# Writing out every period of a software-pipelined decoder kernel instead of looping over them

### Which function is being tuned?

```
x = x + attn0(norm(x))         # l0a: 16 heads of 16, rotary, causal mask, biases
x = x + xattn0(norm(x), ctx)   # l0x: one head of 256, no output projection
x = x + experts(norm(x))       # l0f: 8 experts, the best one of each row, times its gate
x = x + attn1(norm(x))         # l1a: 16 heads, a causal window of 64
x = x + xattn1(norm(x), ctx)   # l1x: 16 heads, RMS norm of q and k, rotary by positions
x = x + ffn1(norm(x))          # l1f: weights and activations rounded to 8-bit steps,
                               #      whole-tensor maxima, silu(gate) * up, then down
```

### What was edited?

`pipeline` becomes a plain Python loop over all periods, which writes each of them out on every engine. Period numbers are then constants everywhere, in waits and in addresses; the order of the operations on each engine stays. All 21 calls of `pipeline` are affected; the loops that load the context (on SP) are not.

```diff
 def pipeline(eng, body, depth, turn=2, count=B):
-    last = count + depth - 1
-    head = 1 + turn if turn > 2 else 2 * turn
-    steady = (count - head) // turn * turn
-    for t in range(head):
-        body(t, t % turn, lambda s, t=t: 0 <= t - s < count)
-    with eng.Fori(head, head + steady - turn + 1, turn) as t:
-        for i in range(turn):
-            body(t + i, (head + i) % turn, lambda s: True)
-    for t in range(head + steady, last):
+    for t in range(count + depth - 1):
         body(t, t % turn, lambda s, t=t: 0 <= t - s < count)
```

### What does the profiler show before the change?

One profiled execution on the slowest core, in us unless ns is written; L12 is line 12 of the kernel. 1 busy time (PEld: TensorE's weight loads), 2 busy tenths in 40 slices (PEclk: granted clock), 3 DMA queues, 4 the chain that ended last, 5 costly groups with the idle time before them and its releaser, 6 DMA issues. The chain is left out here.

```text
span 1711.5 us, 45661 instructions
## 1 busy us (share of the span) xinstructions
PE 1464.5 (86%) x16654; PEld 1100.0 (64%) x16654; DVE 1127.2 (66%) x2829; ACT 674.2 (39%) x1590; POOL 534.1 (31%) x652
## 2 busy tenths in 40 slices
PE   2899999997998999997999999985999999822866
PEld 1677777765996777775777777754777777611323
DVE  4777777763776888885444444434776777757987
ACT  0344444432332111111444444432555555533844
POOL 2333323350111111110000000006888888714007
PEclk9999999998999999998999999997999999975987
DMA  7000000000110000000000000000000000010002
GB/s 261 2 2 0 0 0 0 0 2 16 34 31 19 1 0 0 0 0 1 2 1 0 0 0 0 2 2 16 15 12 12 15 12 13 8 51 0 1 7 92
DMA packets 31919, 26.98 MB, mean 16 GB/s; under 512 B 3033, under 2 KB 30177, under 8 KB 31585
## 3 DMA queue, kind: packets, MB, share of 16 engines
q1 hardware_dynamic: 30528, 25.64, 4.6%
q10 hardware_dynamic: 1312, 0.29, 0.1%
HBM read 21.73 MB, written 4.19 MB: 15 GB/s over the span
## 5 line engine op out<-in xcount | busy, mean ns | idle before, releaser
L605 POOL TENSOR_TENSOR l1x_rms<-l1x_sum_sq,minus_half 128x32 f32<-128x32 f32 x32 | 185.1, 5785 | 2.5
L928 DVE SCALAR_TENSOR_TENSOR x_all<-l0f_pair,l0f_weight,x_all 128x256 f32 (+1 forms) x256 | 123.2, 481 | 34.1 <-PE l0f_pair L894 27.0
L501 DVE TENSOR_TENSOR x_all<-l1a_o_bank,x_all 128x256 f32 (+1 forms) x32 | 13.6, 425 | 138.4 <-PE l1a_o_bank L368 138.4
L122 POOL TENSOR_TENSOR l1a_var_eps<-l1a_mean_var,eps 128x1 f32<-128x1 f32 x32 | 6.1, 191 | 315.1 <-DVE l1a_mean_var L116 315.1
L509 ACT ACTIVATE l1a_probs_t<-l1a_scores 128x512 f32<-128x512 f32 x128 | 73.7, 616 | 65.6 <-PE l1a_scores L334 65.6
L509 ACT ACTIVATE l0a_probs_t<-l0a_scores 128x512 f32<-128x512 f32 x128 | 73.7, 617 | 65.1 <-PE l0a_scores L334 65.1
L589 POOL TENSOR_TENSOR l0a_by_sin<-l0a_qk,tables 128x256 f32<-128x256 f32 x64 | 58.3, 930 | 128.0 <-DVE l0a_qk L441 128.0
L417 DVE TENSOR_REDUCE l0a_neg_max<-l0a_scores 128x4 f32<-128x512 f32 x128 | 79.4, 682 | 28.1 <-PE l0a_scores L303 28.1
L417 DVE TENSOR_REDUCE l1a_neg_max<-l1a_scores 128x4 f32<-128x512 f32 x128 | 79.4, 683 | 25.1 <-PE l1a_scores L303 24.8
L894 PE MATMUL l0f_pair<-experts_high,l0f_xn_high 128*128 128x512 f32 x256 | 89.7, 431 | 0.0
L417 DVE TENSOR_REDUCE l1x_neg_max<-l1x_scores 128x4 f32<-128x512 f32 x128 | 79.5, 683 | 8.6 <-PE l1x_scores L296 8.1
(11 more groups left out here) (330 smaller groups left out, 4008.8 us busy)
## 6 DMA issues: line engine op xcount, KB each, us to landing
l0x_c_t<-in_ctx_t SPq DMA_DIRECT2D x32, 128.0 KB, 2.1
l1x_c_t<-in_ctx_t SPq DMA_DIRECT2D x32, 128.0 KB, 2.1
out<-x_all SPq DMA_DIRECT2D x8, 512.0 KB, 2.9
x_all<-in_x SPq DMA_DIRECT2D x1, 3584.0 KB, 13.1
L_experts_sb<-in_L_experts SPq DMA_DIRECT2D x1, 2048.0 KB, 12.1
L_attn_w_in_sb<-in_L_attn_w_in SPq DMA_DIRECT2D x2, 768.0 KB, 9.3
L_xattn_w_in_sb<-in_L_xattn_w_in SPq DMA_DIRECT2D x2, 768.0 KB, 14.6
l1f_down_raw<-in_w_down SPq DMA_DIRECT2D x1, 704.0 KB, 6.8
```

The costliest lines, as they stand in the source:

```text
L122: pool.tensor_tensor(n.var_eps[:, par, :], n.mean_var[:, par, 1:2], k.eps[:, 0:1], ALU.add).then_inc(n.eps_added, 1)
L501: dve.tensor_tensor(seq(x, b), out_p, seq(x, b), ALU.add).then_inc(x_done, 1)
L605: pool.tensor_tensor(rms[:], sum_sq[:], k.minus_half[:, 0:2 * H], ALU.pow).then_inc(rms_done, 1)
L928: dve.scalar_tensor_tensor(seq(x, b), pair_banks[e // 2][:, e % 2 * D:(e % 2 + 1) * D], weight[:, par, e:e + 1], seq(x, b), ALU.mult, ALU. ...
```

### How fast was the old version?

| what | us |
|---|---|
| median time, 3 runs | 1713.88 |
| the profiled execution's own time | 1714.25 |
| its span, on which the profile's shares are taken | 1711.5 |
| PE busy | 1464.5 |
| DVE busy | 1127.2 |
| ACT busy | 674.2 |
| POOL busy | 534.1 |
| instruction-fetch queues, q8 and q14 | 79 packets, 1.05 MB |

### What was predicted before the run?

The prediction took the matrix engine to set the pace in l0a to l1a, a DVE and POOL chain in l1x, and DVE in l1f. It summed 1713.9 + 5 - 1 - 1.5 to about 1716 us, range 1709 to 1723.

### Faster or slower?

Change in run time: +0.19%.

| | before | after |
|---|---|---|
| median, 15 runs each | 1717.23 | 1719.31 |
| lowest to highest | 1710.80 to 1718.31 | 1717.19 to 1721.35 |
| profiled execution: own time, span | 1714.25, 1711.5 | 1720.78, 1719.0 |

The medians lie 2.1 us apart. The ratio of after to before, which is not the quotient of these two medians, is 1.0019, that is 3.3 us, with a 95% interval of 1.0012 to 1.0027: slower, but by little. In a later comparison it was 1.0029 (1.0012 to 1.0045), and the medians were 5.0 us apart. The kernel before was run anew beside each group of experiments, so its median differs between them (1712.05 to 1717.23 us), and each ratio is to the one run beside it. The two profiled executions lie 7.5 us apart in span, more than the medians do; where these 7.5 us sit is read first.

What follows compares the result with a forecast made beforehand.

Steps and rivals of the forecast that it cites:

- Four parts unchanged: l0a, l0x, l0f and l1a, some 1,130 us: register instructions and branch hide behind matrix work, so they give nothing back.
- Five microseconds more in l1x: In l1x, written-out periods take 10.43 us against 10.21 looped; 24 more of them cost 24 x 0.22, about 5 us.
- One microsecond less in the norms of l1f: In l1f, a norm period takes 1.27 us looped against 1.21 written out, some 1 us less over 20 looped ones.
- 1.5 us less in the down projection: In l1f, two units of the down projection take 13.80 us looped against 12.22 written out, some 1.5 us less.
- The sum: Whole kernel: 1713.9 + 5 - 1 - 1.5, about 1716 us; chances 0.14 faster, 0.50 within 0.2%, 0.36 slower.

### Why was the prediction right, and what it did not see?

**The main cause.** Writing the periods out made the kernel 2 to 5 us slower (ratio 1.0019, interval 1.0012 to 1.0027; 1.0029, 1.0012 to 1.0045, in a later comparison). The cause is a collision in cross-attention l1x, between two multiplications of the rotary step: POOL's sine product and DVE's cosine product. In the loop the two mostly started within 0.01 us of each other, and in 19 of 24 periods DVE was ahead or level and took its usual 0.69 us. Written out, POOL starts 0.07 to 0.08 us ahead in almost every period. Both read all their inputs from SBUF, the on-chip memory; DVE's product then takes 1.20 us instead of 0.69, and 24 periods take 250.26 us instead of 245.10. That the collision makes the 1.20 us is shown from three sides. A 0.19 us pause on POOL in the written-out kernel put DVE first again, brought its product back to 0.69 us, and gave 1704.79 us, where the kernel before, run beside it, took 1715.89. A 0.16 us pause on DVE in the looped kernel made POOL first, its product 1.26 us long, and gave 1722.93 us, where the kernel before, run beside it, took 1712.05. Reading one input of the cosine product from PSUM, the matmul's own memory, left POOL first and still brought DVE back to 0.69 us, and the kernel to 1701 to 1704 us. Why POOL comes first is read from the trace and not tested alone: in the loop two register instructions of 0.05 us each stood ahead of POOL's product and one ahead of DVE's, and written out there are none.

**Four parts unchanged: right.** The prediction said that the matrix-bound parts, l0a to l1a, would gain nothing. The first norm of l1x starts at 1163.1 us after and at 1163.0 before; over all profiles of this study this time differs by up to 3.8 us with or without loops, so a gain or loss of a microsecond would not be seen.

**Five microseconds more in l1x: right, with its mechanism.** It took the written-out period at the end of the old kernel (10.43 us) for all 24, and all 24 came out at 10.43. It said that DVE "seems to be held up" by POOL's early start; the runs make that a fact. What it did not see is that the looped kernel pays as well, and that its 0.22 us a period is a difference of two larger terms. With the cosine product reading PSUM, the 24 looped periods take 241.20 us (10.05 each) and the written-out ones 238.10 (9.92). With these as the times without a collision, it costs 245.10 - 241.20 = 3.9 us looped and 250.26 - 238.10 = 12.2 us written out, the loop itself costs 3.1 us, and 12.2 - 3.9 - 3.1 = 5.2 us is the net loss.

**One microsecond less in the norms of l1f: right.** They take 47.7 us instead of 48.7, with each statistics instruction as long as before, which fits register time on DVE's path. All six kernels that write the norms out take 47.7 us there, and all eight that loop over them 48.7 to 49.3.

**1.5 us less in the down projection: wrong.** The prediction took two units in the loop at 13.80 us and two written out at 12.22 for the price of register time. The stage takes 59.5 us before and 60.6 after; over the profiles of 14 executions it lies between 58.8 and 61.6 us, and the written-out ones are not the shorter. The written-out kernel with the pause on POOL shows it best, since there both pairs are written out. Its timeline, DVE's scaling at the start of units 2, 4 and 6:

```profile
1656.23 2.40 DVE L1419 TENSOR_SCALAR l1f_hidden<-l1f_hidden,l1f_act_inverse 128x2560 f32<-128x2560 f32 x2
...
1668.45 2.69 DVE L1419 TENSOR_SCALAR l1f_hidden<-l1f_hidden,l1f_act_inverse 128x2560 f32<-128x2560 f32 x2
...
1682.05 2.40 DVE L1419 TENSOR_SCALAR l1f_hidden<-l1f_hidden,l1f_act_inverse 128x2560 f32<-128x2560 f32 x2
```

The pairs take 12.22 and 13.60 us. So 1.38 of the supposed 1.58 us is there without any loop, and some 0.2 us is left for register time. The unchanged kernel says the same: its pair that is written out took 12.22 us in the profile before, and up to 13.31 in others. Most of the 1.38 goes with PE's clock while it works on the unit before: the activity of that kernel in the stretch ahead of each of the two later starts (window, length, busy time and count of PE, PEld, DVE, ACT and POOL, granted clock, DMA share, GB/s) is

```profile
1663.07:1668.45 5.38, 5.01 (x24) 2.47 (x24) 4.65 (x8) 2.86 (x2) 5.38 (x6) 0.68 0.11 39
1675.58:1682.05 6.47, 6.47 (x27) 3.08 (x28) 4.65 (x9) 2.86 (x2) 5.85 (x6) 0.50 0.24 80
```

At a granted clock of 0.50 throughout (1.2 GHz) the stretch takes 6.47 us, and with part of it at 2.4 GHz (0.68) 5.38. The old kernel shows the same pair of stretches, 5.39 us at 0.68 and 6.58 at 0.50. The clock differs from execution to execution; in the profile after, the four groups of 48 matmuls of this stage take 8.57 to 11.11 us. That the clock is what lengthens the pair is read from these stretches; no run changes the clock alone.

Two periods of a stage whose clock moves are no measure of a loop's cost; the norms, where DVE sets the pace, were.

**Code fetching: no cost that shows.** A longer program has to be fetched, which could have made the kernel slower. The packets rose from 79 to 198, and the first 1,163 us, where four parts run, grew by 0.1 us. With the cosine product reading PSUM, the written-out kernel, for all its packets, took 1700.96 us against 1703.61 looped.

**The sum.** Measured by profiles it is +5.4 in l1x, +1.9 in its drain, -1.0 in the norms, +1.1 in the down projection and +0.1 ahead of them: 7.5 us between two executions, where the medians differ by 2.1 and, in the later comparison, 5.0. The prediction's change of +2.5 us (5 - 1 - 1.5) holds a term that did not come, the 1.5 us of the down projection; without it the change is +4, also between the two measurements. So the good size of the sum is in part luck. Its 1716 us lies 3.3 below the measured 1719.31 because it starts from 1713.88 us, the median of three runs, which more runs put at 1717.23.

**What stays open.** The drain of l1x is 1.9 us longer in the profile after. The scores of the last sequences run there at a lower clock. The activity of after in two neighbouring stretches (columns as above):

```profile
1497.00:1501.00 4.00, 2.15 (x56) 1.52 (x48) 3.37 (x7) 0.60 (x1) 2.24 (x1) 1.00 0.00 0
1501.00:1505.00 4.00, 3.85 (x54) 3.45 (x55) 0.69 (x3) 1.28 (x4) 0.00 (x0) 0.57 0.02 4
```

PE was busy 2.15 of the 4 us ahead of the fall to 0.57. A group of 32 score matmuls takes 2.09 us there, at 1502.38, and 1.17 us in before, at 1496.38. Four profiles of kernels with l1x written out show the longer drain, two don't, and one of the unchanged looped kernel does, so its link with the change isn't shown.

The parts also don't add up in the medians: with l1x alone written out the kernel took 1.0003 of before (0.9993 to 1.0012), with everything but l1x written out 0.9992 (0.9982 to 1.0001), while the whole change took 1.0019. In the first of these the profile shows the full 5 us in l1x. The other way round, the written-out kernel with the pause on POOL lies 11 us below before, and its profile shows 6.6 us of them.

Some of this lies outside the span that a profile covers: the time that is left out is 2.75 us in the profiled execution before and 1.78 in that after, and in the median of the runs 2.2 to 3.0 us for kernels with loops everywhere and 1.8 for those written out in whole or in part. That is a gain of 0.4 to 1.2 us for writing out that no stage shows, and its cause is open. The rest, up to 4 us in medians of 6 to 29 runs of kernels whose runs spread over some 7 us, stays unexplained.

### What carries over to other kernels?

When two engines are released at nearly the same time, look at which starts first and what the loser then takes: here 0.07 us of order was worth 0.4 us a period (10.43 against 10.01), and by the trace a few register instructions tipped it. Removing control instructions from engines that aren't the bottleneck can therefore cost time. Periods that a kernel already has written out can tell; take them from a stretch whose matrix clock doesn't move. Better than fixing the order is to take away what the two contend for: with one operand in PSUM the kernel was 0.7% faster than before with its loops, and 0.5 and 0.9% faster written out in two comparisons, and only then did writing it out stop costing time.

### What did the runs show of the hardware?

- A DVE product of two SBUF inputs (128x512) and a pair of POOL products (128x256 each), which take 0.69 and 1.41 us undisturbed, take 0.69 and 1.96 if DVE starts level with POOL or a hundredth of a microsecond ahead, and 1.20 and 1.86 if POOL starts 0.07 us ahead. With one DVE input in PSUM they run side by side at 0.69 and 1.41.
- Not every POOL instruction that reads SBUF holds DVE back. Behind a POOL power step (128x32) that had begun 0.45 us earlier, a DVE sum of two SBUF inputs (128x512) took its usual 0.68 us and the step its 5.44. With the sum 0.01 us ahead, the step took 5.97.
- At starts within 0.03 us of each other, either engine can win: the same loop code gave 0.69 us in most periods of one kernel, and 0.69 and 1.24 mostly in turns in another that differed in other parts only.
- A back-branch with its register instructions cost 0.42 us a pass in l1x, where PE waits for the other engines (10.37 against 9.95 us), and nothing that can be seen in l1a, whose periods take 10.81 us either way.
- 119 more packets of code, 1.67 MB, cost no time that the profiles show.
